# When GpSimd may issue the gathers of a batch: after the second choice one batch back instead of two

## The diff under test

The wait in front of a batch's gathers asks for one more raise of `acc_sb`. Batch n's gathers are now issued when the second choice of batch n - 1 is done; before, when that of batch n - 2 was done, which is the last reader of the half of `yg` that they write. Nothing else changes: the same instructions run on every engine, in the same order.

```diff
             for n in range(B):
-                at_least(pool, X["acc_sb"], n - 1)
+                at_least(pool, X["acc_sb"], n)
                 at_least(pool, X["idle"], n)
                 pool.tensor_tensor(idle_q[:, 3:4], ramp_col[:, :], ramp_col[:, :], ALU.mult
                                    ).then_inc(X["idle"], 1)
                 for k in range(TOPK):
                     for t in range(NT):
                         pool.indirect_dma_start(yg[:, n % 2, k, t, :], ...
```

## What the kernel has to compute

```python
def _L1_ffn_ref(x, wg1, bg1, wg2, bg2, We, be):
    ...
    top_vals, top_idx = jax.lax.top_k(probs, K)          # K = 2, E = 20
    gates = jnp.zeros((N, E), xf.dtype).at[jnp.arange(N)[:, None], top_idx].set(top_vals)
    def body(y, eb):
        We_e, be_e, g_e = eb
        return (y + g_e[:, None] * (xf @ We_e + be_e), None)
...
xn = _layernorm(x, axis=-1)
s = _L1_attn_ref(xn, ...)                                # Hyena convolution
g = _silu(_L1_ffn_ref(xn, ...))
x = x + s * g
```

## The kernel as it stood

| what | value |
|---|---|
| median of 3 runs | 1017.77 us (1011.57 to 1020.66) |
| profiled execution, its own time | 1013.65 us |
| its span in the trace | 1011.9 us |
| mean granted TensorE clock | 0.977 of full speed |
| busy share of the span: TensorE, VectorE, ScalarE, GpSimd | 93%, 68%, 46%, 34% |
| gathers (L2255): number, shortest, median, longest on GpSimd | 64, 940 ns, 946 ns, 9518 ns |
| a gather from issue to landing: shortest, median, longest | 2.7, 2.8, 13.0 us |
| last stage: VectorE's second choice of batches 0 to 3 starts at | 840.54, 863.72, 887.35, 911.04 us |
| the same of batches 6 and 7 | 982.12, 997.52 us |
| last stage, time of one turn when it has settled | 23.7 us |

### Profiler output for the unedited kernel

How to read it: one execution, slowest core, us unless ns; L and a number is a source line. 1 busy time by engine, 2 the same in 40 slices (tenths; PEclk the granted TensorE clock), 3 DMA queues, 4 the chain that set the end, 5 groups by cost and what they waited for, 6 DMA issues and landing times.

```text
span 1011.9 us, 18938 instructions
## 1 busy us (share of the span) xinstructions
PE 937.0 (93%) x5844; PEld 710.5 (70%) x5844; DVE 689.8 (68%) x1451; ACT 468.0 (46%) x871; POOL 344.6 (34%) x605
## 2 busy tenths in 40 slices
PE   8789999999999999999999999875889998999996
PEld 6666866776775776776686666565666777888885
DVE  6375577577677677577677567554465438999998
ACT  4446446555545546546636645542222334434441
POOL 4214213712713613613622542343000028733320
PEclk9899999999999999999999999997899999999999
DMA  7945846435634644634533640077877652544421
GB/s 277 121 147 80 176 153 92 116 146 81 131 146 65 126 166 65 121 139 90 96 141 88 98 144 3 20 253 215 259 232 213 211 185 94 167 142 139 141 84 42
DMA packets 88187, 136.70 MB, mean 135 GB/s; under 512 B 9987, under 2 KB 63939, under 8 KB 86084
## 3 DMA queue, kind: packets, MB, share of 16 engines
q1 hardware_dynamic: 69636, 100.75, 40.7%
q0 software_dynamic: 6144, 16.79, 5.3%
q10 hardware_dynamic: 12352, 18.48, 5.3%
HBM read 79.36 MB, written 55.57 MB: 133 GB/s over the span
## 4 chain that ended last, share of the span: by engine, by line
PE 34%; issue 30%; POOL 16%; DVE 9%; DMA 3%; ACT 3%; SPq 1%; POOLq 0%; DVEq 0%; ACTq 0%
PE PS L2032 7%; POOL PT L1850 6%; POOL slots_in L664 4%; PE PS L317 3%; POOL h L1833 3%; PE PS L1053 3%; PE PS L1025 3%; PE PS L1067 3%; PE PS L373 3%; PE PS L828 2%; PE PS L2015 2%; POOL idle_p L1844 2%; PE PS L340 1%; PE PS L408 1%; DVE tmp L481 1%
## 5 line engine op out<-in xcount | busy, mean ns | idle before, releaser
L1562 DVE TENSOR_REDUCE Mneg<-PS 128x2 f32<-128x1024 f32 (+2 forms) x192 | 194.9, 1043 | 60.6 <-PE PS L1029 59.4
L1316 ACT ACTIVATE PT<-PS 128x512 f32<-128x512 f32 (+1 forms) x384 | 172.4, 530 | 114.7 <-PE PS L1053 112.9
L1844 POOL TENSOR_TENSOR idle_p<-neghalf 128x1 f32<-128x1 f32 x128 | 25.2, 197 | 301.0 <-ACT PT L1316 301.0
L1025 PE MATMUL PS<-ks,qs 96*128 96x256 f32 (+3 forms) x512 | 118.0, 339 | 3.2 <-issue 2.1
L1053 PE MATMUL PS<-qs,ks 96*128 96x512 f32 (+3 forms) x512 | 118.5, 349 | 2.7 <-ACT PT L1316 1.5
L1053 PEld LDWEIGHTS PS<-qs,ks 96*128 96x128 f32 x512 | 85.4, 188 | 36.9 <-ACT PT L1316 19.1
L828 PE MATMUL PS<-xnT,Wgu 128*128 128x512 f32 x384 | 103.3, 410 | 5.9 <-DVE h L1505 5.9
L2032 PE MATMUL PS<-Wes,xbT 128*128 x336 | 98.9, 406 | 3.7 <-issue 2.3
L1850 POOL TENSOR_SCALAR_AFFINE_SELECT PT<-PT 128x256 f32<-128x256 f32 x256 | 99.0, 410 | 0.0
L1067 PE MATMUL PS<-PT,V 128*32 128x512 f32 (+3 forms) x1024 | 86.8, 445 | 6.1 <-POOL PT L1850 4.9
L828 PEld LDWEIGHTS PS<-xnT,Wgu 128*128 128x128 f32 x384 | 69.9, 191 | 29.0 <-DVE h L1505 9.3
(11 more groups left out here) (239 smaller groups left out, 1595.2 us busy)
## 6 DMA issues: line engine op xcount, KB each, us to landing
qs<-qk_parts SPq DMA_DIRECT2D x96, 128.0 KB
ks<-qk_parts SPq DMA_DIRECT2D x96, 128.0 KB
slots_out<-yb ACTq DMA_DIRECT2D x28, 384.0 KB, 3.2
xb<-slots_in SPq DMA_DIRECT2D x83, 128.0 KB, 2.7
qk_parts<-qhl SPq DMA_DIRECT2D x16, 512.0 KB, 2.7
qk_parts<-khl SPq DMA_DIRECT2D x16, 512.0 KB, 3.1
xn2T_parts<-xn2T SPq DMA_DIRECT2D x8, 1024.0 KB, 4.9
xT<-xn2T_parts ACTq DMA_DIRECT2D x7, 1024.0 KB
```

Of the source, the lines that this page charges most:

```text
L1025: pe.matmul(out, qs[:, hd, P * qt:P * qt + P], ks[:, hd, 0:keys], start=n % a_bank == 0, stop=False, skip_group_check=True)
L1316: act.activation(PT[:, g % 2, j, 512 * n:512 * n + width], PS[:, 4 + n, 0:width], ACT.Exp, scale=SCALE).then_inc(S["exped"], 1)
L1562: dve.tensor_reduce(out=Mneg[:, 0, qt, heads[0]:heads[-1] + 1], in_=all_of, op=ALU.max, axis=AX.X, negate=True).then_inc(S["maxed"], 1)
```

## On the chip

New time over old: 1.0427, so slower.

The changed kernel took 1059.07 us (median of 10 runs, 1051.11 to 1067.33); the kernel before took 1015.79 us in the runs beside it (median of 10). The ratio is 1.0427, with a 95% interval of 1.0394 to 1.0461: slower by 43.3 us, outside the stated range of 1011 to 1050 us and close to the 1062 us of the rival that the prediction named.

The account below looks back on a forecast made before the run. The prediction took a last-stage loop of VectorE and TensorE, 23.7 us a turn, as the bound. With no gain, 0 to 0.5 us at the end and some 3 us for batch 1 and turns after, it forecast 1021 us, range 1011 to 1050.

Parts of the forecast that it names:

- the rival that the prediction named: Last stage: late first choice removes VectorE's 1.1 us pause, turns take about 29 us, 1062 us; no chance of its own.
- a settled turn has enough time: Settled turns of the last stage: a batch's eight gathers still fit into one turn, with 5.3 us left.
- the end alone: Batch 7, the last: first and second choice end 1.2 us later, mostly absorbed by VectorE's idle time; cost 0 to 0.5 us.
- the first place: Batch 1: if its first gather is held up, VectorE's next products start 4.7 us later, which the loop doesn't give back.
- the step that weighed whether the gather slips in: Batch 1's first gather: held up costs 4.7 us, slipping in costs nothing; some 3 us taken, including disturbed turns after it.
- the feedback: Last stage: a late first choice removes VectorE's pause, holding up the next batch's first gather; some 44 us lost in all.

## Looking back

### Why the prediction was wrong

**The main cause.** The change puts the start of a batch's gathers directly behind VectorE's second choice. There VectorE, when it has no pause, begins a run of 15 instructions that each read two tensors held on the chip in SBUF, 9.0 us long without a gap, and GpSimd's first instruction, a small tensor_tensor of 128x1 elements ahead of the gathers, did not end until that run did: 9.00 us instead of 0.19. With two shorter hold-ups later in the turn (gathers of 2.33 and 3.36 us instead of 0.95) the gathers landed about 25.5 us behind the second choice's end, later than the turn of 23.7 us allows. ScalarE's first choice waited for them (76.5 us in eight waits, before 7.5 in two), and a turn took 29.0 us. With VectorE's products held back once, for 1 us behind the first second choice, and everything else as changed, the kernel took 1018.89 us instead of 1059.07, against 1017.04 for the kernel before.

**Right: a settled turn has enough time.** The prediction counted 5.3 us of slack for eight gathers in one turn. It added the 2.8 us of landing to the end of the last gather, while the profile counts them from its start (898.22), so the rows of before give 6.3 us. With the wait changed for every batch but batch 1 the kernel took 1017.63 us, a ratio of 0.9998 (0.9965 to 1.0031).

**Right: the end alone costs nothing much.** The prediction gave 0 to 0.5 us for the last batch from a good turn. In that same run, whose last batch followed a good turn, the last two second choices stood 15.75 us apart instead of 15.40.

**Right in kind: the first place.** The prediction put the danger at batch 1 and its price at 4.7 us, by which VectorE's next products start later. With batch 1's wait changed alone they started 31.2 us behind the first second choice's start instead of 26.1, 5.1 us later. The turn from that second choice to the next took 29.6 us instead of 23.2, and the whole stage 5.9 us more; the median was 5.5 us higher, with a ratio whose interval (0.9998 to 1.0067) just reaches 1. The landing came out as predicted, in part by luck: the prediction had the last gather 25.6 us behind the end of the first second choice (867.8 - 842.2), and in the changed kernel it landed there, at 25.6 us (873.87 - 848.31), although the 9 us fell on GpSimd's small instruction ahead of the gathers and not on the first gather, and although the last gather took 3.65 us from its start to its landing, where the prediction had put 2.8 us behind its end.

**Wrong: the step that weighed whether the gather slips in.** The prediction treated this as luck, because 32 gathers of four settled turns had passed by the same products, and so booked some 3 us for batch 1 and the turns behind it; the stage lost 44.8 us. The rows of before did not show luck. VectorE's first product behind the first second choice, and the one in a settled turn:

```profile
842.13 0.69 DVE L481 TENSOR_TENSOR tmp<-Vf,HA 128x512 f32<-128x512 f32 x1
...
890.09 0.69 DVE L481 TENSOR_TENSOR tmp<-Vf,HA 128x512 f32<-128x512 f32 x1 [1.08 <-ACT Vf L442]
```

In each settled turn VectorE waited 1.07 to 1.09 us for ScalarE behind the second choice, and GpSimd's first instruction started within that pause (889.10, the products at 890.09). Behind the first second choice there was no pause (it ended at 842.21, the products had started at 842.13), and the gather that started at 842.54 took 9.52 us. In the changed kernel the order was the bad one in all seven turns, and the 9.0 us (12.0 in the last) came in all seven.

**Wrong: the weight of the feedback.** The prediction described the loop as its strongest rival, with a turn of about 29 us and 1062 us in all; measured were 29.0 and 1059.07. Behind a late first choice ScalarE's copies for the filter start without waiting for TensorE (at 904.48 in one turn), and the first is ready before VectorE's second choice ends (906.28), so VectorE doesn't pause, so GpSimd is shut out again. The kernel thus has two steady rhythms with this wait, 23.7 and 29.0 us a turn, and the first turn chooses between them: with batch 1 issued early, or with one pause, it stayed in the fast one for all the rest. With batch 1 changed alone the slow one ended after one turn, because later batches had their second turn of lead, though a gather was held up for 9.89 us there too. The rival should have been the forecast, as its first step had already happened once in the trace, at the place where the change was to start.

**What holds GpSimd up.** With the products written as scalar_tensor_tensor with a factor of 1.0, on the same two SBUF inputs, the hold-up was 9.01 us and the time 1057.70 us, so it isn't tensor_tensor as such. With the two instructions that read PSUM, which TensorE's matmuls write, moved ahead to stand behind nine of the run's instructions instead of fifteen, the hold-up was 5.39 us, so it ends with the run. With GpSimd's small instruction as a memset, that passed in 0.10 us and the first gather took 9.54 us, so both an instruction that reads SBUF and a gather are shut out, and one that only writes is not. Two SBUF inputs are not the whole condition: hold-ups also ended where VectorE's short filter (L457) began, which reads two SBUF tensors and takes its factors from a third, and a gather that started while it ran took 1.02 us. Why GpSimd gets in there and not between the products isn't shown.

By the Trainium skill (SBUF — State Buffer, Who interferes with whom) a VectorE instruction with two SBUF inputs contends with a GpSimd instruction that reads SBUF and not with one that only writes it, and the ports that the two engines share are an exclusive lock. The traces agree on the reader and the writer, with 9.00 us for the reading tensor_tensor and 0.10 us for the memset. The same section tells of a probe in which tensor_tensor did not stall a DMA, and infers as the reason that tensor_tensor takes only the read side of the shared ports, while making the DMA's descriptors needs the write side. Here the gathers of 9.52 and 9.54 us were held up, and the measurement decides for these gathers, which take their row numbers from SBUF (`pos`); a plain DMA from GpSimd was not run.

**Open.** What lets GpSimd pass in the midst of a run is not settled. With a pause ahead of the run its gathers went through the same products at 0.95 us each, and VectorE's instructions then followed at 0.64 us instead of 0.60 now and then. In the kernel before even the small instruction, started in the midst of the products at 870.62 behind gathers that had been passing, took only 0.42 us. Without a pause it got in at none of the 14 boundaries within a run of 15. No run here varied the length of the pause, so the shortest that is enough isn't known.

### What to carry to other kernels

Before you move the start of GpSimd's work to behind an instruction of VectorE, look at what VectorE does next: if a long unbroken run of instructions with two SBUF inputs follows, GpSimd may wait for its end, and 1 us of VectorE's idle time there can be worth tens of us. Where an instruction in the trace has once taken ten times its usual time, find the order of starts around it, and take that as the rule for every place where the change sets up the same order. Ask also whether a late turn makes the next one late: if the pause that saved it comes from slack, losing the slack once can cost it in every turn.

### What the runs showed of the hardware

- An elementwise GpSimd instruction of 128x1 elements that reads SBUF took 0.19 to 0.26 us when VectorE's run was not under way, and 9.00 us when it started 0.16 us behind its first instruction; with a run of nine instead of fifteen it took 5.39 us, and in the last turn, where twenty such instructions run on end, 12.01 us.
- VectorE itself lost nothing to this. Its 128x512 products on fp32 followed at 0.60 us both as tensor_tensor and as scalar_tensor_tensor with a factor of 1.0.
- The hold-up moves rather than shrinks when the run is split: 5.39 us and then 5.95 us on the second gather, where it had been 9.00 and 2.33.
- Not every VectorE instruction with two SBUF inputs shuts GpSimd out: gathers that started while the short filter's four scalar_tensor_tensor instructions ran, which take a factor per partition, took 0.98 to 1.02 us, and these instructions followed at 0.66 us.
